# Values and projection of a first attention: emptied by ScalarE and added by GpSimd instead of VectorE

## What was changed

For the values of batches 2 to 7, ScalarE copies the bank into the tile of the values, and GpSimd adds the bias there in place. For the projection of batches 0 to 6, ScalarE copies the bank into the tile `res`, and GpSimd adds it to x. VectorE did each of these in one instruction; it keeps the values of batches 0 and 1 and the projection of batch 7. What waited for VectorE's addition (the products with the values, the statistics after the projection) now waits for GpSimd's; the bank is free after ScalarE's copy. The first load of a later weight, which goes into `res`, waits for the last use of that tile.

```diff
--- before.py
+++ after.py
@@ -799,9 +799,11 @@
             misc_uses.append((kind, *key))
 
     s_full = Signal(nc, "misc_full", misc_uses)
-    s_mact = Signal(nc, "misc_by_act", [m for m in misc_uses if m[0] in BY_ACT
-                                        or (m[0] == "v1" and m[3] == 1)])
-    s_mdve = Signal(nc, "misc_by_dve", [m for m in misc_uses if m[0] in BY_DVE or (m[0] == "v1" and m[3] == 0)])
+
+    by_act = [m for m in misc_uses if m[0] in BY_ACT or (m[0] == "v1" and m[3] == 1)
+              or (m[0] == "v" and m[1] >= 2) or (m[0] == "op" and m[1] < NB - 1)]
+    s_mact = Signal(nc, "misc_by_act", by_act)
+    s_mdve = Signal(nc, "misc_by_dve", [m for m in misc_uses if m not in by_act])
     misc_before = dict(zip(misc_uses[1:], misc_uses))
 
     def misc_free(*use):
@@ -824,6 +826,8 @@
     s_rstd = Signal(nc, "rstd", lns)
     s_norm = Signal(nc, "normed", of("apply"))
     s_norm_a = Signal(nc, "normed_by_act", [k[:2] for k in of("scale") if k[2] == 1])
+    s_vb = Signal(nc, "values_plus_bias", [k for k in of("v") if k[0] >= 2])
+    s_xo = Signal(nc, "x_plus_projection", [k for k in of("op") if k[0] < NB - 1])
     s_xb = Signal(nc, "x_plus_bias", of("bias_x"))
     s_hi = Signal(nc, "qk_high", of("q", "k"))
     s_k0 = Signal(nc, "k_first", [(0,)])
@@ -963,7 +967,7 @@
     def x_done(b, stage):
 
         if stage == "r":
-            return s_mdve.at("op", b)
+            return s_xo.at(b) if b < NB - 1 else s_mdve.at("op", b)
         if stage == "c":
             return s_comb.at(b, 3)
         return s_mdve.at("op1", b)
@@ -1004,7 +1008,7 @@
 
         def qk_weights(a):
             if a == 0:
-                SP.wait_ge(*low_done("k", NB - 1))
+                SP.wait_ge(*s_xo.at(NB - 2))
             elif a == 1:
                 SP.wait_ge(*s_full.at("fin", NG - 1))
             else:
@@ -1170,7 +1174,7 @@
 
         def pv(Gr, kb, j):
             b, g = Gr // 4, Gr % 4
-            PE.wait_ge(*s_mdve.at("v", b))
+            PE.wait_ge(*(s_vb.at(b) if b >= 2 else s_mdve.at("v", b)))
             if Gr:
                 PE.wait_ge(*s_oT.at(Gr - 1))
             PE.wait_ge(*s_ex.at(Gr, kb, j))
@@ -1460,6 +1464,24 @@
             S.activation(qkp[1][:, 0, :].bitcast(F32R), misc[:, :], ACT.Identity,
                          bias=bqk[:, 1:2]).then_inc(*s_hi.inc("k", b))
 
+        def v_rows(b):
+            if b < 2:
+                return
+
+            ACTE.wait_ge(*s_v1s.at(b % 2))
+            ACTE.wait_ge(*pv_done(b - 2))
+            ACTE.wait_ge(*s_full.at("v", b))
+            S.copy(vst[b % 2][:, :, :, 0:8],
+                   misc[:, :].rearrange("p (t h d) -> p t h d", t=4, h=16)).then_inc(*s_mact.inc("v", b))
+
+        def op(b):
+            if b == NB - 1:
+                return
+            if b:
+                ACTE.wait_ge(*s_xo.at(b - 1))
+            ACTE.wait_ge(*s_full.at("op", b))
+            S.copy(res[:, :], misc[:, :]).then_inc(*s_mact.inc("op", b))
+
         def scale(stage, b, half):
             rstd, nm = ln_sets[LN_SET[stage]][3:5]
             ACTE.wait_ge(*s_rstd.at(stage, b))
@@ -1627,7 +1649,7 @@
                 ACTE.wait_ge(*s_gm.at(*s_gm.marks[n - 3]))
             S.activation(sr[n % 3], gu[n % 3][0], ACT.Silu).then_inc(*s_gs.inc(b, c))
 
-        mine = {"turn_": turn, "q": q_rows, "k": k_rows, "scale": scale, "lam": lam_, "zero": zero, "consts": consts,
+        mine = {"turn_": turn, "q": q_rows, "k": k_rows, "v_": v_rows, "op_": op, "scale": scale, "lam": lam_, "zero": zero, "consts": consts,
                 "shift_": shift, "exp": exp_, "take": take, "at_": at, "rturn_": rturn, "lexp": logits, "place_": place,
                 "xturn": xturn, "hidden": hidden, "outward": outward, "turn1": turn1, "v1": v1_, "heads": heads, "warm": warm_,
                 "exp1": exp1, "turnp": turnp, "values": values, "rturn1": rturn1, "gturn": gturn,
@@ -1712,11 +1734,11 @@
             low_part(what, b, bank[0] if (what, b) == ("k", 0) else misc)
 
         def v_rows(b):
+            if b >= 2:
+                return
             i = b % 2
             DVE.wait_ge(*s_full.at("v", b))
             DVE.wait_ge(*s_v1s.at(i))
-            if b >= 2:
-                DVE.wait_ge(*pv_done(b - 2))
             V.tensor_tensor(vst[i][:, :, :, 0:8], misc[:, :].rearrange("p (t h d) -> p t h d", t=4, h=16),
                             bvp[:, 0, :].rearrange("p (h d) -> p h d", d=8)[:, None, :, :]
                             .broadcast_to([128, 4, 16, 8]), ALU.add).then_inc(*s_mdve.inc("v", b))
@@ -1773,6 +1795,8 @@
                                    ALU.mult, ALU.add).then_inc(*s_diff.inc(b))
 
         def op(b):
+            if b < NB - 1:
+                return
             DVE.wait_ge(*s_full.at("op", b))
             DVE.wait_ge(*s_xb.at(b))
             V.tensor_tensor(x[:, B4(b), :], misc[:, :].rearrange("p (t d) -> p t d", t=4), x[:, B4(b), :],
@@ -2291,6 +2315,22 @@
             G.tensor_tensor(x[:, B4(b), :], x[:, B4(b), :], bvp[:, 1, :][:, None, :].broadcast_to([128, 4, 128]),
                             ALU.add).then_inc(*s_xb.inc(b))
 
+        def v_rows(b):
+            if b < 2:
+                return
+            POOL.wait_ge(*s_mact.at("v", b))
+            G.tensor_tensor(vst[b % 2][:, :, :, 0:8], vst[b % 2][:, :, :, 0:8],
+                            bvp[:, 0, :].rearrange("p (h d) -> p h d", d=8)[:, None, :, :]
+                            .broadcast_to([128, 4, 16, 8]), ALU.add).then_inc(*s_vb.inc(b))
+
+        def op(b):
+            if b == NB - 1:
+                return
+            POOL.wait_ge(*s_mact.at("op", b))
+            POOL.wait_ge(*s_xb.at(b))
+            G.tensor_tensor(x[:, B4(b), :], res[:, :].rearrange("p (t d) -> p t d", t=4), x[:, B4(b), :],
+                            ALU.add).then_inc(*s_xo.inc(b))
+
         def stack(b, m):
             i, part, m = b % 2, m // 8, m % 8
             a, n = m // 2 % 2, m % 2
@@ -2443,7 +2483,7 @@
                             ALU.mult).then_inc(*s_aw.inc(b, c))
 
         begin()
-        mine = {"ln_": ln, "ln2": ln2, "bias_x": bias_x, "zero": zero, "zero_more": zero_more, "consts": consts, "ones": ones, "stack": stack, "parts": parts,
+        mine = {"ln_": ln, "ln2": ln2, "bias_x": bias_x, "v_": v_rows, "op_": op, "zero": zero, "zero_more": zero_more, "consts": consts, "ones": ones, "stack": stack, "parts": parts,
                 "land": land, "choose": chosen, "ahead": ahead,
                 "pick": place, "number": rows_at, "scatter": scatter, "rows": rows, "weights": weights,
                 "fetch": fetch, "norm": norm, "gate": gate}
```

## The computation

```python
def _L0_attn_ref(x, Wq, bq, Wk, bk, Wv, bv, Wp, bp, ...):      # x here is the normalised x
    q = (x @ Wq.T + bq)...;  k = (x @ Wk.T + bk)...
    v = (x @ Wv.T + bv).reshape(Bb, Nn, H, hd).transpose(0, 2, 1, 3)
    a1 = softmax(q1 @ k1 * scale);  x1 = a1 @ v1               # heads 0 to 7
    a2 = softmax(q2 @ k2 * scale);  x2 = a2 @ v2               # heads 8 to 15
    return concatenate([x1 - lv * x2, x2], axis=-1) @ Wp.T + bp

x = x + _L0_attn_ref(_layernorm(x), ...)
x = x + _L0_ffn_ref(_layernorm(x), ...)      # 8 experts, top 2, with a capacity
x = x + _L1_attn_ref(_layernorm(x), ...)
x = x + _L1_ffn_ref(_layernorm(x), ...)
```

## Baseline

| | before |
|---|---|
| median of 3 runs | 1536.84 us |
| profiled execution | 1540.83 us, span 1539.4 us |
| busy over the span | PE 1461.9 (95%), DVE 1075.9 (70%), ACT 940.1 (61%), POOL 738.0 (48%) |
| busy in the 50 us from 150 to 200 | PE 48.45, DVE 46.06, ACT 40.02, POOL 28.04 |
| busy in the 50 us from 250 to 300 | PE 47.91, DVE 46.01, ACT 39.79, POOL 28.89 |
| granted TensorE clock in these stretches | 1.00 |
| waits from 150 to 420: weight load of the scores (L1148) for the maxima (L1753) | 88.5 us in 133 waits |
| the same stretch: maxima for the scores | 18.7 us in 44 waits |

### One profiled run, no edit

The page is one execution under the profiler, slowest core; times in us unless marked ns, Lnnn a source line. Parts: engine busy times, 40 slices in busy tenths (PEclk is TensorE's granted clock), DMA queues, the critical chain, the costliest instruction groups (busy, mean ns, idle before and its releaser), DMA issues.

```text
span 1539.4 us, 26335 instructions
## 1 busy us (share of the span) xinstructions
PE 1461.9 (95%) x8801; PEld 864.8 (56%) x8801; DVE 1075.9 (70%) x3430; ACT 940.1 (61%) x2448; POOL 738.0 (48%) x1260
## 2 busy tenths in 40 slices
PE   4999999999999999989999999999999999998999
PEld 2433443443338889865565655556565655655666
DVE  5999999998964776547667677776767677663333
ACT  4578877877785333436767576675757667572221
POOL 7433556655546643544636354454636444342222
PEclk9999999999999999999999999999999999998999
DMA  7366555445425565720000000000000000020421
GB/s 134 65 159 146 115 133 138 94 114 144 124 92 179 179 233 179 244 93 1 15 1 15 1 10 7 1 16 1 15 1 12 4 1 2 1 56 0 97 69 55
DMA packets 70600, 113.39 MB, mean 74 GB/s; under 512 B 18857, under 2 KB 35114, under 8 KB 70458
## 3 DMA queue, kind: packets, MB, share of 16 engines
q0 software_dynamic: 33104, 61.73, 16.6%
q1 hardware_dynamic: 36928, 49.19, 10.8%
q10 hardware_dynamic: 434, 0.79, 0.2%
HBM read 71.86 MB, written 39.91 MB: 73 GB/s over the span
## 4 chain that ended last, share of the span: by engine, by line
PE 61%; DVE 23%; ACT 9%; issue 3%; POOL 2%; DMA 1%; ACTq 0%; POOLq 0%; DVEq 0%
DVE mx L1753 8%; PE bank L1366 6%; ACT ar L1593 6%; PE pS L1333 6%; PE bank L1346 5%; PE bank L1177 4%; PE pS L1148 4%; PE bank L1375 4%; PE bank L1266 3%; PE pS L1252 3%; PE bank L1414 3%; PE pS L1253 3%; PE bank L1318 3%; PE bank L1303 3%; PE bank L1168 2%
## 5 line engine op out<-in xcount | busy, mean ns | idle before, releaser
L2435 POOL TENSOR_SCALAR ar<-ar,rd 128x512 f32<-128x512 f32 (+3 forms) x512 | 263.8, 534 | 294.7 <-DVE rd L2168 294.4
L1593 ACT ACTIVATE ar<-ar,nm 128x512 f32<-128x512 f32 (+3 forms) x512 | 285.0, 558 | 166.5 <-DVE nm L2159 166.3
L1753 DVE TENSOR_REDUCE mx<-pS 128x1 f32<-128x512 f32 x512 | 322.4, 683 | 30.6 <-PE pS L1148 30.5
L2159 DVE CUSTOM_DVE_ANT_0 ar<-pS,maskf 128x512 f32<-128x512 f32 (+3 forms) x512 | 228.4, 484 | 18.3 <-PE pS L1333 16.3
L1503 ACT ACTIVATE ar<-bank 128x512 f32<-128x512 f32 x342 | 196.3, 599 | 53.3 <-PE bank L1168 50.4
L1148 PE MATMUL pS<-all_r 64*128 64x512 f32 x512 | 213.7, 486 | 6.4 <-DVE mx L1753 4.3
L1346 PE MATMUL bank<-identr,all_r 128*128 128x128 f32 x1280 | 200.9, 287 | 14.9 <-ACT ar L1603 6.8
L1346 PEld LDWEIGHTS bank<-identr,all_r 128*128 128x128 f32 x1280 | 133.1, 142 | 115.3 <-issue 78.8
L1148 PEld LDWEIGHTS pS<-all_r 64*128 64x128 f32 x512 | 90.3, 192 | 150.7 <-DVE mx L1753 143.9
L1333 PE MATMUL pS<-ar 64*128 64x512 f32 (+3 forms) x1024 | 173.8, 458 | 0.0
L1366 PE MATMUL bank<-ar 128*64 128x512 f32 (+3 forms) x1024 | 153.4, 442 | 0.6 <-ACT ar L1603 0.6
(11 more groups left out here) (304 smaller groups left out, 2638.1 us busy)
## 6 DMA issues: line engine op xcount, KB each, us to landing
rows_in<-zrow SPq DMA_DIRECT2D x16, 1024.0 KB, 5.4
ar<-gd SPq DMA_DIRECT2D x16, 512.0 KB, 6.6
all_r<-dk POOLq DMA_DIRECT2D x56, 128.0 KB, 3.8
dk<-xT SPq DMA_DIRECT2D x21, 256.0 KB, 3.0
dq<-xT SPq DMA_DIRECT2D x16, 256.0 KB, 4.0
rows_out<-ar SPq DMA_DIRECT2D x32, 128.0 KB
all_r<-dq POOLq DMA_DIRECT2D x28, 144.0 KB, 3.8
all_r<-dq POOLq DMA_DIRECT2D x28, 128.0 KB, 3.4
```

Source lines behind the costliest of these rows:

```text
L1593: S.activation(p, p, ACT.Exp, bias=nm1[:, c:c + 1], scale=-1.0, accum_out=den1[:, c:c + 1]).then_inc(*s_e1.inc(u, a))
L1753: V.tensor_reduce(mx[Gr % 2][:, col:col + 1], bS[n % 3], AX.X, ALU.max, negate=True).then_inc(*s_mx.inc(Gr, c))
L2159: V.tensor_tensor_reduce(pr_[pi][:, 0:w], pS[u % 2][:, 512 * a:512 * a + w], maskf[:, 512 - w:512], -0.125, 3e38, ALU.add, ALU.min, accum_ ...
L2435: G.tensor_scalar(p, p, rd1[:, c + a:c + a + 1], 1.0, ALU.mult, ALU.mult).then_inc(*s_p1.inc(u, a))
```

## Measured

The kernel needs nearly the same time, 0.29% more.

The kernel takes 1542.12 us after the change (median of 19 runs, 1537.72 to 1547.49), beside 1537.85 us before it (19 runs). The ratio is 1.0029 with an interval of 1.0019 to 1.0039, so it is slower by 0.29%; the medians lie 4.3 us apart. The profiled execution took 1543.67 us, span 1542.4 us.

The account below looks back on a forecast made before the run. VectorE was taken to set the pace of the first attention. Values -3 us, projection +2.5 us in six batches and -0.5 us in the seventh gave about -1 us: 1536 us, range 1531 to 1540.5 us.

Parts of the forecast that it names:

- the engine that everything waits for: First attention, 150 to 200 us: VectorE sets the pace, busy 46.1 of 50 us; waits for TensorE only 23.8 in 350.
- The values: Six additions of the values leave VectorE, no near reader: at most 4.1 us won, perhaps 3 after what TensorE keeps.
- The projection: Seven additions before the statistics: VectorE stands 1.3 us for GpSimd, going on 0.6 us later in six batches.
- the four transfer issues: GpSimd issues them from 167.96 to 170.11 us, so its projection addition can end at 171.4 at the earliest.
- after slack: Projection in six batches: the loss of up to 3.5 us becomes perhaps 2.5 us.
- the seventh batch: Projection of the last moved batch: no transfers ahead of GpSimd's addition, so about 0.5 us given back.
- the sum -3, +2.5, -0.5 = -1 us: Whole kernel: values -3, projection in six batches +2.5, seventh batch -0.5; about -1 us, 1536 us.
- The other way out: Projection quarter: late statistics and exponentials cost about 1.2 us per batch, values return half; 1541 us; slower by over 0.2%: 0.24.
- the late exponentials of ScalarE: Projection quarter: ScalarE's extra copy pushes exponentials back 0.6 us; expected beside the stall, but adding to it in the slower case.

## Afterwards

### Why the prediction was wrong

**The main cause.** The prediction was 1536 us, about 1 us less than before; measured were 1542.12 us, 4.3 us more. The change makes the kernel slower because VectorE, which sets the pace of the first attention, now waits for GpSimd in front of the statistics that follow the projection: 7.3 us in seven waits, 0 before. With the projection alone moved, the kernel took 1541.49 us against 1536.89 us (ratio 1.0028) and had the same 7.3 us of waits. With the whole change and the statistics taken one quarter later there were no such waits, and it took 1534.01 us (ratio 0.9979). Moving the values alone made it slightly faster (1535.1 against 1536.89 us, ratio 0.999 with an interval of 0.9981 to 0.9999).

**What sets the pace.** The prediction took VectorE as the engine that everything waits for. That was right: what VectorE lost at the statistics, the whole attention lost. In batch 3 its timeline reads, before the change:

```profile
220.60 1.29 DVE L1753 TENSOR_REDUCE mx<-pS 128x1 f32<-128x512 f32 x2 [0.53 <-PE pS L1148]
221.80 0.68 DVE L1778 TENSOR_TENSOR x<-bank,x 128x512 f32<-128x512 f32 x1
222.40 1.28 DVE L1753 TENSOR_REDUCE mx<-pS 128x1 f32<-128x512 f32 x2
223.60 0.47 DVE L1664 BATCH_NORM_STATS2 ln_st<-x 128x6 f32<-128x128 f32 x2
```

and after it:

```profile
222.03 2.55 DVE L1775 TENSOR_REDUCE mx<-pS 128x1 f32<-128x512 f32 x4 [0.51 <-PE pS L1152]
225.68 0.49 DVE L1686 BATCH_NORM_STATS2 ln_st<-x 128x6 f32<-128x128 f32 x2 [1.10 <-POOL x L2331]
```

From the first maximum to the statistics it is 3.00 us before and 3.65 us after. The lifted addition held its place for 0.60 us (221.80 to 222.40; its 0.68 us overlap the next start). So the statistics could have begun at 222.03 + 2.40 = 224.43, and they began 1.25 us later than that. 1.25 - 0.60 = 0.65 us are lost, and the products of the next quarter came 0.67 us later for it (a step of 0.77 us, less 0.10 us won just ahead).

**The values: right mechanism, too large.** The prediction expected 3 us of at most 4.1 (six times 0.68 us; by starts the place of one is 0.60 us, and so at most 3.6). The trace of the changed kernel shows 0.46 to 0.60 us won in each of six batches and about 0.2 us given back one quarter later in five, 2.2 us net. What takes the 0.2 us back was not traced.

**The projection: the step that failed.** The prediction saw the wait, named its length (1.3 us; 1.27 us in the batch that it had read, 1.10 in the next ones) and its cause, the four transfer issues and then 1.3 us of addition. It then counted 0.6 us of lateness for six batches, 3.5 us, shaved it to 2.5 us "after slack", and credited the seventh batch with 0.5 us. That is 2.0 us net, and the trace showed 4.2 us. The 0.6 us was right for three batches (0.67 us each, waits of 1.10 us), but there was no slack to shave, as the rows of batch 3 show. The first two batches lost 1.2 and 0.8 us, since the wait was 1.6 and 1.3 us there, and the sixth only 0.2 us with a wait of 0.64 us; the prediction had carried one batch over to all. The last batch, without issues in front, waited 0.46 us and gave back nothing. So the sum -3, +2.5, -0.5 = -1 us should have been -2.2 + 4.2 = +2.0 us.

**What it did not think of: TensorE's clock.** The other 1 to 2 us of the measured difference (3.0 and 4.3 us in two timings) are not explained by waits. The granted clock in stretches of the kernel after the change (us; busy time of PE, PEld, DVE, ACT, POOL with the number of instructions; granted clock as a share of 2.4 GHz; DMA share, GB/s):

```profile
330.00:332.00 2.00, 2.00 (x15) 1.29 (x19) 0.90 (x3) 2.00 (x6) 1.67 (x2) 1.00 1.47 178
332.00:334.00 2.00, 1.51 (x14) 0.55 (x6) 1.93 (x8) 1.75 (x6) 0.00 (x0) 1.00 0.56 45
334.00:336.00 2.00, 1.87 (x13) 0.80 (x15) 2.00 (x6) 2.00 (x5) 1.54 (x5) 1.00 0.00 0
336.00:338.00 2.00, 2.00 (x10) 0.34 (x10) 1.66 (x5) 0.63 (x2) 2.00 (x5) 0.54 0.33 67
338.00:340.00 2.00, 2.00 (x12) 1.59 (x10) 1.50 (x7) 0.60 (x1) 0.70 (x2) 0.60 0.98 177
340.00:342.00 2.00, 2.00 (x17) 0.75 (x16) 1.45 (x3) 1.48 (x4) 1.75 (x6) 1.00 0.24 43
```

VectorE's wait falls mainly into 330 to 332 (0.90 us busy of 2), TensorE has its gap in 332 to 334 (1.51 of 2), and from 336 on it runs at 1.2 GHz, half of its 2.4, for 3.4 us. That cost 1.58 us. A second trace of the same kernel has it three times, at a cost of about 1.45 us each, for instance here:

```profile
226.00:228.00 2.00, 1.51 (x13) 0.88 (x9) 1.97 (x6) 1.76 (x7) 0.25 (x1) 1.00 0.13 23
228.00:230.00 2.00, 1.88 (x8) 0.57 (x11) 2.00 (x5) 2.00 (x5) 1.41 (x4) 0.77 0.00 0
230.00:232.00 2.00, 2.00 (x11) 0.42 (x3) 1.01 (x4) 0.02 (x1) 2.00 (x5) 0.50 0.32 64
```

Of eight traces, the four of kernels in which an engine newly waits for GpSimd have one, one, three and three such stretches between 100 and 450 us, and the other four (the kernel before, the values alone, the two with later statistics) have none. Each of the eight stretches begins 0.2 to 3.0 us after the end of a gap of TensorE that comes from a wait for GpSimd, its own or VectorE's. That ties the stretches to the stalls. But the length of the gap is not the whole of it: the kernel before has six gaps of 0.58 to 0.59 us in its attention and no fall, and the gap ahead of the fall at 336 us is 0.49 us. It is not shown that the stretches make the whole of the 1 to 2 us, since only profiled executions tell of the clock, and the second timing of the unaltered change (1540.15 us against 1537.14) would also fit with less. The Trainium skill says ("TensorE: Matmul & The Clock Gate", Part 1) that a monitor gates TensorE's clock between 1.2 and 2.4 GHz by how busy the engine has been recently. The traces agree as far as they go: in this stage the clock fell only behind gaps of TensorE, and not behind each of them.

**The other way out.** The prediction named a loss at the projection that nothing makes up as the way to a slower kernel, and put 1541 us to it, with the late exponentials of ScalarE as half of the reason. The time came out there, but ScalarE had no such part: with its copies left in place and the wait gone the kernel was 2.9 us faster than before.

**Where the gain would have been.** Later statistics alone, in the kernel before, cost about 2 us (1539.61 us, ratio 1.0014). So the thirteen moved additions are worth about 5 us once no engine waits for them, and the change as it stands turns this into a loss by one wait in each batch. Moving four transfer issues of GpSimd behind the addition cut that wait to 3.1 us in all but made the kernel slower still (1545.35 us, ratio 1.0056). The small transfer with the turned maxima then landed 3.8 to 4.1 us after its issue instead of 1.4 to 2.4 us, GpSimd stood about 2.6 us for it in four batches, and had the parts of the maxima ready too late, so that TensorE stood 10.2 us for them.

### What to carry to other kernels

When a short step is taken off the engine that sets the pace, look at what that same engine does next with the result: if it reads it one quarter later, its own 0.68 us become a copy of 0.59, whatever stands in the other engine's queue (here 2.15 us of transfer issues) and an addition of 1.3 us, and the saving turns into a wait. Move what has no near reader (the values), or move the reader back as well, and pay for that place by itself first. On an engine that is saturated, count a wait in full and allow no slack, and read it in every batch and not in one. When transfer issues are moved, look at which other transfer they now run beside, and who waits for that one.

### What the hardware showed

An addition of 128x512 with two operands takes GpSimd 1.29 to 1.30 us, and the addition that it replaced took VectorE 0.68 us. The Trainium skill ("GPSIMD Engine Reference", section 4.1) gives GpSimd as about half as fast for additions with two inputs, and the rows agree: 1.9 times as long, though VectorE read one operand from PSUM and GpSimd both from SBUF.

Unexpected was how small a disturbance goes before a fall of the clock: the weight load of the scores waits 1.40 us instead of 0.84 us, TensorE has 1.51 us busy of 2, and a quarter later it sometimes runs at 1.2 GHz and loses 1.4 to 1.6 us, where the wait itself had cost the batch 0.8 to 1.0 us.

A transfer of 16 KB from SyncE landed 1.4 to 2.4 us after its issue in the changed kernel, and 3.8 to 4.1 us after it, in all of five batches, when GpSimd had issued four transfers in the 2.2 us before.
